# Two attention layers on one core: the causal mask of the row maxima moved from VectorE to an accumulating TensorE matmul, maxima taken over two PSUM banks at once, value products of a step joined

### What does this kernel compute?

```python
q, k, v = split_heads(x @ Wq + bq), split_heads(x @ Wk + bk), split_heads(x @ Wv + bv)
q, k = rotary(q), rotary(k)
scores = jnp.einsum('bhqd,bhkd->bhqk', q, k) / jnp.sqrt(8.0)
scores = jnp.where(causal, scores, -jnp.inf)
attn = softmax(scores)                  # second layer: e / (sum(e) + 1e-8), with the row's maximum taken off
ctx = jnp.einsum('bhqk,bhkd->bhqd', attn, v)
x = x + ctx @ Wo + bo
x = x + layernorm(x) @ (int4(kernel) + a @ b) + bias
```

### What was edited?

The causal mask of the maxima becomes a second matmul of 128 columns that adds a bf16 triangle into the diagonal block of the bank. VectorE then reduces two banks with one plain instruction: for the four later query tiles the two banks hold both key halves of one head, for the four earlier ones the same tile of two heads. The ring of maxima has 4 banks instead of 3. The bank of the small transposes is given up for this, and they share a bank with the side work. The four scores and four maxima of a step are issued in a row, and then the transposes, the side work and the joined value products, up to 512 columns at once. The ring of the exponentials' tiles goes from 4 to 3. The rows of the next group but one are loaded at step 2 of a slot instead of 8, but for groups 8 and 12. ScalarE instead of VectorE copies the transposed parts. Side work is placed at other steps.

```diff
-M_RING = 3
-P_RING = 4
+M_RING = 4
+P_RING = 3
+MAX_STEPS = [[(KT - 1 - t // 2, 2 * (t % 2) + j // 2, CHUNK * (j % 2), CHUNK if j % 2 == 0 else CHUNK - P * (t // 2))
+              for j in range(J)] for t in range(KT)]
+MAX_STEPS += [[(CT - 1 - t, j, 0, P * (CT - t)) for j in range(J)] for t in range(CT)]
+UNITS = 2
+PER_UNITS = UNITS * NSTEP
+def units_with(m):
+    return m // (J // UNITS) + 1
...
-    place_side(GPB * (_b + 1), 0, 1, _first, (0, 1, 5, 6), (10, 11, 12, 15))
-    place_side(GPB * (_b + 1), 0, 1, _second, (7, 8, 13, 14), (18, 19, 20, 22))
+    place_side(GPB * (_b + 1), 0, 1, _first, (0, 2, 6, 7), (12, 14, 16, 17))
+    place_side(GPB * (_b + 1), 0, 1, _second, (4, 5, 9, 11), (18, 19, 21, 23))
+PARTS_AT, CTX_AT = (8, 1), (10, 3)
+LOAD_AT = (2, 8)
...
-        MAX_BANK, S_BANK, O_BANK, X_BANK, T_BANK = 0, M_RING, 5, 6, 7
+        MAX_BANK, S_BANK, O_BANK, X_BANK = 0, M_RING, 6, 7
...
-                    if t == 8 and 0 <= N < GROUPS - 2:
+                    if 0 <= N < GROUPS - 2 and t == LOAD_AT[N + 2 in (GPL, GPL + GPB)]:
                         load(N + 2)
...
+                            m = (u + NSTEP) * J + 2 * q
+                            T, head, _key, w = MAX_STEPS[t][2 * q]
+                            at, to = CHUNK * (m % M_RING), top[(N + 1) % BUFS]
+                            dve.wait_ge(max_scores, m + 2)
+                            if t < KT:
+                                n = CHUNK + MAX_STEPS[t][2 * q + 1][3]
+                                nc.vector.tensor_reduce(to[:, T, head:head + 1], max_banks[:, at:at + n], AX.X,
+                                                        ALU.max).then_inc(max_done, 1)
                             else:
-                                nc.vector.tensor_reduce(dst[:, T, j:j + 1], bank[MAX_BANK + m % M_RING][:, 0:w], AX.X,
+                                pair = max_banks[:, at:at + 2 * CHUNK].rearrange("p (j n) -> p j n", j=2)
+                                nc.vector.tensor_reduce(to[:, T, head:head + 2], pair[:, :, 0:w], AX.X,
                                                         ALU.max).then_inc(max_done, 1)
-                        side(u, j)
+                        side(u, q)
+                        if N > 0 and t == 4 and N < GROUPS and q == 1:
+                            finish_ctx(N - 1, 0)
+                        if t == 11 and 0 <= N < GROUPS and q == 1:
+                            finish_ctx(N, 1)
...
                             if m >= M_RING:
-                                pe.wait_ge(max_done, m - M_RING + 1)
+                                pe.wait_ge(max_done, units_with(m - M_RING))
+                            diagonal = key + mw == P * (T + 1)
+                            ins = nc.tensor.matmul(bank[MAX_BANK + m % M_RING][:, 0:mw],
+                                                   qg[k1][0:MAX_ROW, head, P * T:P * (T + 1)],
+                                                   kg[k1][0:MAX_ROW, jk, key:key + mw], start=True, stop=not diagonal)
+                            if diagonal:
+                                ins = nc.tensor.matmul(bank[MAX_BANK + m % M_RING][:, mw - P:mw], ident16[:, :],
+                                                       causal[:, :], start=False, stop=True)
+                            ins.then_inc(max_scores, 1)
-                        if j % 2 == 1 and PV_LAG <= u < GROUPS * NSTEP + PV_LAG:
-                            product(u - PV_LAG, j // 2)
...
                         if t == at and 0 <= G < GROUPS:
-                            pe.wait_ge(*t_left)
-                            t_left = transpose(G, cc)
+                            pe.wait_ge(*x_left[X_BANK])
+                            x_left[X_BANK] = transpose(G, cc)
                     if u in SIDE:
                         b = side_bank(u)
                         pe.wait_ge(*x_left[b])
                         x_left[b] = use(*SIDE[u], b)
+                    if PV_LAG <= u < GROUPS * NSTEP:
+                        product(u - PV_LAG)
```

More of the change, by code:

```diff
@@ L140 @@
     _first, _second = PER_BATCH * _b + 1, PER_BATCH * _b
-    place_side(GPB * (_b + 1), 0, 1, _first, (0, 1, 5, 6), (10, 11, 12, 15))
-    place_side(GPB * (_b + 1), 0, 1, _second, (7, 8, 13, 14), (18, 19, 20, 22))
-    place_side(GPL + GPB * (_b + 1), 1, None, _first, (0, 1, 6, 8), ())
-    place_side(GPL + GPB * (_b + 1), 1, None, _second, (5, 7, 11, 12) if _b == 0 else (4, 5, 9, 10), ())
+    place_side(GPB * (_b + 1), 0, 1, _first, (0, 2, 6, 7), (12, 14, 16, 17))
+    place_side(GPB * (_b + 1), 0, 1, _second, (4, 5, 9, 11), (18, 19, 21, 23))
+    place_side(GPL + GPB * (_b + 1), 1, None, _first, (0, 2, 6, 7) if _b == 0 else (0, 1, 6, 8), ())
+    place_side(GPL + GPB * (_b + 1), 1, None, _second, (4, 5, 9, 11) if _b == 0 else (4, 5, 9, 10), ())
+PARTS_AT, CTX_AT = (8, 1), (10, 3)
+LOAD_AT = (2, 8)
+assert not any(u % NSTEP in PARTS_AT + CTX_AT for u in SIDE if u >= 0 and u < GROUPS * NSTEP)
 QUANTISE = NSTEP
@@ L204, in hybrid @@
         top = [sb(f"top{k}", [P, KT, J]) for k in range(BUFS)]
-        top_lo = [sb(f"top_lo{k}", [P, KT, J]) for k in range(BUFS)]
-        masked = sb("masked", [P, M_RING, CHUNK], BF16)
         rest = sb("rest", [P, 2, CT, J])
@@ L213, in hybrid @@
         attn = sb("attn", [P, KT, BATCH * DIM])
-        bank = [ctx.enter_context(nc.psum_tensor(f"bank{i}", [P, CHUNK], F32)) for i in range(8)]
-        MAX_BANK, S_BANK, O_BANK, X_BANK, T_BANK = 0, M_RING, 5, 6, 7
-        assert S_RING == 2 and J % S_RING == 0
+        max_banks = ctx.enter_context(nc.psum_tensor("max_banks", [P, M_RING * CHUNK], F32))
+        bank = [max_banks[:, CHUNK * i:CHUNK * (i + 1)] for i in range(M_RING)]
+        bank += [ctx.enter_context(nc.psum_tensor(f"bank{i}", [P, CHUNK], F32)) for i in range(M_RING, 8)]
+        MAX_BANK, S_BANK, O_BANK, X_BANK = 0, M_RING, 6, 7
+        assert PER % S_RING == 0 and PER % M_RING == 0
         HEAD_BANK = {"q": (0, 1), "k": (2, 3), "v": (4, 5), "ln_T": (6, 7)}
@@ L287, in score_bank @@
             ring = S_RING + M_RING
-            return (S_BANK, S_BANK + 1, *range(MAX_BANK, S_BANK))[n % ring], (e - S_RING if n < S_RING else e - ring)
+            return (*range(S_BANK, O_BANK), *range(MAX_BANK, S_BANK))[n % ring], (e - S_RING if n < S_RING else e - ring)
         def group(G):
@@ L414, in _ @@
                                      tiles(x_sb, i)).then_inc(out_done, 16)
-                    if t == 2 and 0 <= N < GROUPS:
+                    if t == PARTS_AT[1] and 0 <= N < GROUPS:
                         send_max_rows(N, 0)
-                    if t == 8 and 0 <= N < GROUPS - 2:
+                    if 0 <= N < GROUPS - 2 and t == LOAD_AT[N + 2 in (GPL, GPL + GPB)]:
                         load(N + 2)
-                    if t == 9 and N + 1 < GROUPS:
+                    if t == PARTS_AT[0] and N + 1 < GROUPS:
                         send_max_rows(N + 1, 1)
@@ L614, in side @@
                     normalise(2 * l + 2, i, j)
-                if j != 1:
+                if j != J - 1:
                     return
-                kind, l, i = SIDE.get(u - 1, (None, None, None))
+                kind, l, i = SIDE.get(u, (None, None, None))
                 if kind in QK:
@@ L621, in side @@
                     act.wait_ge(attnT_psum, posted(l, i))
-                    nc.scalar.copy(xnT[:, i, :], bank[side_bank(u - 1)][:, :]).then_inc(attnT_done, 1)
+                    nc.scalar.copy(xnT[:, i, :], bank[side_bank(u)][:, :]).then_inc(attnT_done, 1)
                 if kind == "ffn_ln_T":
-                    copy_xnT(2 * l + 1, i, side_bank(u - 1))
+                    copy_xnT(2 * l + 1, i, side_bank(u))
                 if kind == "ln_T":
                     copy_xnT(2 * l, i, X_BANK)
-                for ago, action in ((7, round_part0), (9, round_part1)):
+                for ago, action in ((6, round_part0), (8, round_part1)):
                     kind, l, i = SIDE.get(u - ago, (None, None, None))
@@ L630, in side, with copy_parts @@
                         action(l, i, QK.index(kind))
+            def copy_parts(G, c):
+                act.wait_ge(parts_psum, halves(G, c))
+                if G > 0:
+                    act.wait_ge(max_rows[c], G * 16 * J)
+                nc.scalar.copy(top_partsT[c][:, :], bank[X_BANK][0:J * PARTS, 0:CHUNK // 2].bitcast(BF16)) \
+                    .then_inc(partsT_done, 1)
             def copy_ctx(G, c):
@@ L660, in _ @@
                             side(u, j)
+                        if t == PARTS_AT[0] and N < GROUPS:
+                            copy_parts(N + 1, 1)
                         continue
@@ L669, in _ @@
                                              ACT.Exp, scale=SCALE).then_inc(exp_done, 1)
[L670 to L673, removed]
                         side(u, j)
+                    if t == PARTS_AT[1]:
+                        copy_parts(N, 0)
+                    if t == PARTS_AT[0] and N + 1 < GROUPS:
+                        copy_parts(N + 1, 1)
```

(83 more changed lines are left out.)

26 lines of the change are left out of this document (7 added, 19 removed).

### What does the profiler show before the change?

How to read it: one execution, slowest core, us unless ns; L and a number is a source line. 1 busy time by engine, 2 the same in 40 slices (tenths; PEclk the granted TensorE clock), 3 DMA queues, 4 the chain that set the end, 5 groups by cost and what they waited for, 6 DMA issues and landing times.

```text
span 671.0 us, 14234 instructions
## 1 busy us (share of the span) xinstructions
PE 569.9 (85%) x5186; PEld 238.5 (36%) x5186; DVE 486.8 (73%) x1652; ACT 399.0 (59%) x913; POOL 247.0 (37%) x424
## 2 busy tenths in 40 slices
PE   4003799799999999999689999999679999999975
PEld 2001333233333443443223443443223444334334
DVE  3672988688888877878558877778558878888213
ACT  3010167467677668667456668668456667676851
POOL 6253484122212245585302245585302233212123
PEclk9555989799999999999979999999979999999995
DMA  8421222010101001120201011130201011100001
GB/s 178 122 96 72 61 61 72 28 47 2 46 10 40 14 34 33 47 80 30 82 13 71 13 62 33 62 91 26 82 18 71 10 64 34 68 8 2 3 1 31
DMA packets 17845, 32.15 MB, mean 48 GB/s; under 512 B 1744, under 2 KB 12656, under 8 KB 16048
## 3 DMA queue, kind: packets, MB, share of 16 engines
q1 hardware_dynamic: 16992, 30.41, 14.1%
q10 hardware_dynamic: 784, 0.84, 0.6%
HBM read 19.32 MB, written 7.34 MB: 40 GB/s over the span
## 4 chain that ended last, share of the span: by engine, by line
PE 69%; DMA 11%; DVE 8%; ACT 7%; SPq 2%; issue 2%; POOL 1%; ACTq 0%; DVEq 0%
PE bank L951 23%; PE bank L998 20%; PE bank L1006 15%; DMA qg<-top_partsT 5%; ACT probs L668 4%; PE bank L878 3%; PE bank L929 2%; DVE masked L848 2%; PE bank L872 2%; DMA rot<-rot 2%; PE bank L914 2%; DMA kg<-scratch_k 2%; DVE top_lo L853 2%; DMA scratch_q<-qk_parts 1%; ACT xn L595 1%
## 5 line engine op out<-in xcount | busy, mean ns | idle before, releaser
L668 ACT ACTIVATE probs<-bank 128x512 f32<-128x512 f32 (+3 forms) x768 | 337.8, 491 | 178.7 <-PE bank L998 176.1
L848 DVE CUSTOM_DVE_ANT_0 masked<-bank,causal 128x256 bf16<-128x256 f32 (+3 forms) x512 | 228.4, 485 | 99.5 <-PE bank L1006 97.8
L1006 PE MATMUL bank<-kg,qg 125*128 125x512 bf16 (+3 forms) x768 | 247.0, 335 | 48.9 <-DMA kg<-scratch_k 44.3
L998 PE MATMUL bank<-qg,kg 128*128 128x512 bf16 (+3 forms) x768 | 244.8, 334 | 27.5 <-DMA qg<-top_partsT 24.1
L951 PE MATMUL bank<-probs,vg 128*32 128x256 f32 (+3 forms) x3072 | 204.8, 339 | 3.4 <-ACT ctxT L638 1.1
L561 POOL TENSOR_SCALAR_AFFINE_SELECT probs<-probs 128x512 f32<-128x512 f32 x128 | 81.3, 635 | 289.6 <-ACT probs L668 289.6
L853 DVE TENSOR_REDUCE top_lo<-bank 128x1 f32<-128x512 f32 x256 | 163.5, 683 | 28.9 <-PE bank L1006 28.8
L998 PEld LDWEIGHTS bank<-qg,kg 128*128 128x128 bf16 x768 | 72.3, 98 | 166.3 <-ACT probs L668 105.9
L1006 PEld LDWEIGHTS bank<-kg,qg 125*128 125x128 bf16 x768 | 76.0, 99 | 90.4 <-issue 48.8
L951 PEld LDWEIGHTS bank<-probs,vg 128*32 128x32 f32 x3072 | 60.7, 108 | 126.6 <-issue 96.8
L848 DVE DVE_READ_ACCUMULATOR2_ANT top<- 128x1 f32 x512 | 41.6, 81 | 0.0
(11 more groups left out here) (65 smaller groups left out, 364.6 us busy)
## 6 DMA issues: line engine op xcount, KB each, us to landing
qg<-scratch_q SPq DMA_DIRECT2D x16, 576.0 KB
kg<-scratch_k SPq DMA_DIRECT2D x24, 192.0 KB
rot<-rot SPq DMA_DIRECT2D x32, 128.0 KB, 2.4
scratch_k<-qk_parts SPq DMA_DIRECT2D x8, 384.0 KB, 2.6
scratch_q<-qk_parts SPq DMA_DIRECT2D x8, 384.0 KB, 2.8
turn<-in_tables SPq DMA_DIRECT2D x4, 512.0 KB
qg<-top_partsT SPq DMA_DIRECT2D x128, 3.0 KB
kg<-scratch_k SPq DMA_DIRECT2D x24, 48.0 KB
```

The lines of the kernel that those rows point to most:

```text
L668: nc.scalar.activation(probs[u % P_RING][:, j, 0:width(t)], bank[score_bank(e)[0]][:, 0:width(t)], ACT.Exp, scale=SCALE).then_inc(exp_done, 1)
L848: nc.vector.tensor_tensor_reduce(masked[:, m % M_RING, 0:w], bank[MAX_BANK + m % M_RING][:, 0:w], causal[:, CHUNK - w:CHUNK], 1.0, LOWEST, ...
L998: nc.tensor.matmul(bank[sbank][:, 0:w], kg[k][:, jk, P * kt:P * (kt + 1)], qg[k][:, j, q0:q0 + w], start=True, stop=True).then_inc(scores, 1)
L1006: nc.tensor.matmul(bank[MAX_BANK + m % M_RING][:, 0:mw], qg[k1][0:MAX_ROW, j, P * T:P * (T + 1)], kg[k1][0:MAX_ROW, jk, key:key + mw], sta ...
```

### What were the times without the change?

| what | value |
|---|---|
| time, median of 3 runs (lowest to highest) | 674.34 us (671.35 to 674.81) |
| span of the profiled execution | 671.0 us |
| its own time | one of 671.35, 674.34 and 674.81 us |
| TensorE busy | 569.9 us, 85% |
| VectorE busy | 486.8 us, 73% |
| ScalarE busy | 399.0 us, 59% |
| TensorE busy from 185 to 265 us | 78.55 of 80 us |
| VectorE there | 65.05 us |
| reduction of 512 columns by VectorE | 683 ns |
| masked maximum of 512 columns by VectorE | 687 ns, and 81 ns to read it out |

### What happened to the run time?

Run time went up by 7.9%.

The changed kernel takes 724.66 us (median of 4 runs, 723.5 to 730.02) against 673.05 us of the kernel before on the same chip: a ratio of 1.0786, with a 95% interval from 1.0739 to 1.0833. It is slower, as forecast, but by about 50 us and not by 23: the time lies above the predicted range of 656 to 719 us.

What follows compares the result with a forecast made beforehand. The prediction took TensorE to bound the steady slots. Its sum was 674 + 20 (15 slots) + 8 (side work) - 5 = 697 us, range 656 to 719 us, with a chance of 0.67 for slower.

Steps and rivals of the forecast that it cites:

- Relief of VectorE worth little, since TensorE sets the pace: Steady slots, 185 to 265 us: TensorE is busy 78.55 of 80 us, VectorE not full, so relieving VectorE gains little.
- Joining the products saves one fixed cost per step, and the waits of four scores on two banks eat most of it: Value products and scores: one block less in each of 12 steps, -2.8 us a slot; masks and waits together +4.1 us.
- A plain slot loses 1.3 us: Each of 15 slots: +4.1 us of masks and waits against -2.8 us from joining, net +1.3 us, +20 us in all.
- the price of the waits for the exponentials: Fourth score starts 1.56 us after the first, not 1.3, waiting for the second's exponential; within +4.1 us a slot, masks included.
- The masks' matmuls cost 0.06 us each: TensorE's maxima: 32 mask matmuls of 128 columns a slot, a quarter of 0.22 us each, +1.9 us a slot.
- Side work must wait for the shared bank, 8 us: Steps 4 and 11: side work waits until VectorE empties the shared bank after both reductions; about 11 places, 0.7 us each.
- The earlier load takes one of three waits for the maxima's rows away, 4.6 us, and the two others grow by 2 us each: Maxima's rows: first wait goes, about 4.6 of 24.1 us; the others, nearly 10 us, stay, perhaps 2 us longer.
- The first slot gives 4 us back: The first slot, taken to be held by VectorE, was to give about 4 us.

### Why was the prediction right in its direction and wrong in its size?

The forecast said slower, 697 us, with a range up to 719; it took 724.66 us, against 673.05 us before.

**The main cause.** TensorE bounded the kernel before: it was busy 78.55 of 80 us in the steady stretch. The change gives it a second matmul for each masked maximum, and it makes it wait in two new places: for ScalarE's exponentials, when four scores follow one another on two banks, and for VectorE, which has to empty the PSUM bank that side work and transposes now share. A slot without side work went from 31.04 to 33.28 us. If all 15 slots carry that, it is 34 of the 51 us; ten slots with side work lose 20 us more; the start, the end and the earlier load give 3 us back.

The mask by TensorE, alone in the kernel before, made it 689.29 us, 16 us more. The products joined, alone in it, made it 690.75 us, 18 us more. These two do not add up: with the products back in halves the changed kernel took 720.57 us, only 4 us less than with them joined, since masks fill gaps that joining opens. Between the mask alone and that kernel lie 31 us, nearly all in slots with side work. About half of them is the order of VectorE on the shared bank: normalising the contexts ahead of its reductions instead of behind them made the changed kernel 709.72 us, 15 us less (tried with the products joined). The other half is not taken apart. The places of the side work, the shorter ring of exponentials' tiles, the paired reductions and the copies that ScalarE took over were never tried alone.

**Relief of VectorE worth little, since TensorE sets the pace: nothing speaks against it.** VectorE's busy time fell from 486.8 to 444.2 us while the span rose by 50.8 us. The relief was not tried by itself.

**Joining the products saves one fixed cost per step, and the waits of four scores on two banks eat most of it: the mechanism is right and shown, but the waits eat more than all of it.** The joined block takes 1.00 us where two halves take 1.14 plus a second turn. Yet a step of full width took 3.16 us with joined products alone, and 3.09 us in halves: TensorE stood before the third score until ScalarE had read the first. With each exponential cut to half its columns in the changed kernel, a plain slot fell from 33.28 to 31.20 us at the same work of TensorE.

The Trainium skill, "ScalarE: Activation LUTs", section "Rules for kernel authors", gives about 0.83 ns per element and 0.3 us per ACTIVATE. The exponentials of the kernel before take 276 ns for 128 and 598 ns for 512 columns, so 322 ns for 384: 0.84 ns per element, which agrees; the fixed part that is left, 276 less 107, is 0.17 us, and the measurement decides. The 0.60 us of a 512-column exponential is more than two matmuls of 0.22 us can cover.

**A plain slot loses 1.3 us: the first term that was too small.** It lost 2.25 us; over 15 slots this step missed by 14 us. The step that failed is the price of the waits for the exponentials. The forecast had 4.1 us of losses a slot, 1.9 of them masks and so 2.2 us of waits, against 2.8 us saved by joining. By that, joining alone would have gained 0.6 us a slot; measured alone it lost 1.48. If 2.8 us is what it saves, the waits cost 4.3 us there and not 2.2.

Two things make the difference. The forecast read 0.26 us of wait from one step of full width (a fourth score 1.56 us after the first instead of 1.3), and in the steady slots this step took 1.63 us. And it put only 2.2 us on twelve steps, 0.18 us a step, as if narrower steps waited less. They wait more. With joined products alone, the third score began 0.47 to 0.48 us after the maximum ahead of it in steps of 512 columns and in steps of 128, but that matmul fills 0.22 us in the first and 0.06 us in the second. The six narrower steps account for 1.05 of the 1.48 us.

With the masks in the gaps that joining opens the two parts together lose 2.25 us, less than the 3.15 of their sum (1.48 and 1.67). The copies of the contexts, which ScalarE makes between the exponentials of two steps, had been left out of the sum; moved by two exponentials, they changed a plain slot by 0.27 us and the time not at all, so their place is not the missing term.

**The masks' matmuls cost 0.06 us each: right.** They lie 0.06 us before the next score in the trace. The Trainium skill, "TensorE: Matmul & The Clock Gate", section "Wait — 56ns, not 53.3ns?", gives a measured 56 ns from one 128-column matmul to the next; the trace agrees. A plain slot lost 1.67 us to them where 1.9 was forecast. Over the whole run the mask alone cost 16 us and not the 28 us of 15 slots at 1.9, as slots with side work had room for some of it and the three waits for the maxima's rows shortened by 4.1 us in all.

**Side work must wait for the shared bank, 8 us: the second term that was too small, right in mechanism and half in size.** The forecast had 11 waits of 0.7 us. The trace has 11 of them before the last stretch, of 1.0 to 1.8 us and 15.5 us in all, since VectorE's two reductions and three small instructions all stand ahead. With the last stretch TensorE's waits for the contexts' normalisation sum to 16.9 us in the changed kernel, after 2.4 us before, and those for the values' bias to 4.9 us after 0.8. Taking the first kind away gave 15 us back, and the ten slots with side work lost 20 us of their own, not 8. The second kind was not thought of in the forecast; it was not tried alone.

**The earlier load takes one of three waits for the maxima's rows away, 4.6 us, and the two others grow by 2 us each: right in the first part.** The wait of 4.64 us is gone. The slot that had it came out 2.8 us shorter, though a plain slot grew by 2.25, so the gain is 5.0 us. Of the two others one hardly grew, from 9.60 to 9.85 us, and the other went from 9.82 to 12.56 us: 3 us together.

**The first slot gives 4 us back: wrong.** The first slot of attention starts no later than before: its first recorded matmul is a maximum at 89.36 us (the score ahead of it is one of the missing records), where the first score began at 89.65 us before. But the slot itself is then about 6 us longer, because TensorE stands still in it:

```profile
96.78 0.61 PE L987 MATMUL bank<-qg,kg 128*128 128x512 bf16 x1 [4.33 <-ACT probs L669]
```

In the chain of waits that leads to this score, the exponentials stand behind a rounding of ScalarE that waits for GpSimd:

```profile
94.47 1.12 POOL rot L317
95.61 0.62 ACT qk_parts L578
96.23 0.51 ACT probs L669
```

The change moved this rounding one step closer to its source. The variants of the changed kernel with split products, with the normalisation first and with the later copy all have this stop (4.83, 4.92 and 4.31 us); the kernel before and the two with one part of the change alone have none of over 1 us there. That the moved rounding is its cause is read from the chain and was not tried.

### What carries over to other kernels?

When one engine has no gaps, expect little from the work that another engine is spared, and expect to pay for each small instruction put on the full engine: the masks cost 1.67 us of a plain slot where their own time is 1.9. Work that lies between two uses of a ring of two buffers is what hides the other engine's time: before it is moved to the end of the step to save a fixed cost, lay the start of each use beside the end of the release, and look for a stretch of the old trace that already runs in the new order. Do it for the narrowest step too: here the matmuls that should cover the exponential shrank with the width as much as the exponential did, and the wait was longer in narrow steps, not shorter. When two users come to share a PSUM bank, the engine that empties it should do so first in its step, not behind its bulk work: here that order alone was worth 15 us in a change that cost 51. And parts tried alone need not add up: joining cost 18 us by itself and 4 us on top of the rest.

### What did the runs show of the hardware?

One reduction of VectorE over two neighbouring banks works and saves a fixed cost: 1024 columns took 1.22 us, two single ones of 512 take 2 x 683 ns. A matmul that adds into a bank right behind the one that filled it took its 0.06 us and no more: there was no visible wait for the first to drain. Neither paid here, as TensorE was the bound.

With four scores in a row on two banks, a maximum between each two of them, the third score began 0.47 to 0.48 us after the second maximum whether all were 512 or 128 columns wide, where the matmul itself takes 0.22 or 0.06 us.
